# Two message-passing layers over a sparse graph on one core: source nodes in six classes instead of four, finished block by block

**Profiler page.** One profiled execution on the slowest core, in us unless ns is written; L12 is line 12 of the kernel. 1 busy time (PEld: TensorE's weight loads), 2 busy tenths in 40 slices (PEclk: granted clock), 3 DMA queues, 4 the chain that ended last, 5 costly groups with the idle time before them and its releaser, 6 DMA issues.

```text
span 4137.6 us, 16171 instructions
## 1 busy us (share of the span) xinstructions
PE 351.0 (8%) x2106; PEld 316.3 (8%) x2106; DVE 2233.4 (54%) x4217; ACT 112.1 (3%) x203; POOL 3035.1 (73%) x2859
## 2 busy tenths in 40 slices
PE   1100000001000000000000000000000000254445
PEld 1000000000000000000000000000000000244444
DVE  9878889798111441644555873107312440376768
ACT  0000000000000000000000000010000000010101
POOL 7777777777677757777777777777777637777770
PEclk9999999999999999999999999999999999677666
DMA  1222112294122561332332011011101201345453
GB/s 34 24 41 31 21 26 30 44 27 31 30 44 26 126 114 16 108 87 76 107 92 61 9 31 28 11 30 34 36 26 38 74 13 38 94 125 132 126 127 105
DMA packets 451224, 235.29 MB, mean 57 GB/s; under 512 B 335515, under 2 KB 408590, under 8 KB 449962
## 3 DMA queue, kind: packets, MB, share of 16 engines
q1 hardware_dynamic: 267344, 95.48, 11.6%
q0 software_dynamic: 93200, 74.29, 10.8%
q10 hardware_dynamic: 90570, 64.49, 6.6%
HBM read 132.91 MB, written 110.93 MB: 59 GB/s over the span
## 4 chain that ended last, share of the span: by engine, by line
POOL 38%; issue 15%; DVE 12%; DMA 4%; PE 2%; SPq 1%; POOLq 1%; DVEq 0%; ACT 0%
POOL arena L836 19%; POOL x_d L849 8%; POOL arena L827 6%; POOL arena L844 3%; DMA hist_d<-arena 2%; DVE arena L1908 2%; DVE arena L1905 2%; POOL arena L895 2%; PE ps_all L1098 2%; DVE ps_all L1699 1%; DVE ps_all L1702 1%; DVE arena L1706 1%; DMA arena<-m_d 1%; SPq L714 1%; DVE arena L1922 1%
## 5 line engine op out<-in xcount | busy, mean ns | idle before, releaser
L836 POOL DMA_INDIRECT arena<-tab_d,arena x783 | 827.4, 1057 | 267.6 <-issue 238.2
L768 POOL DMA_INDIRECT arena<-in_x_dram,arena x784 | 820.5, 1047 | 261.3 <-issue 255.0
L1699 DVE TENSOR_TENSOR ps_all<-arena 128x288 f32<-128x288 f32 (+8 forms) x110 | 126.5, 1150 | 973.0 <-DMA arena<-tab_d,arena 571.6
L827 POOL DMA_INDIRECT arena<-rec_d,e_idx x434 | 481.4, 1109 | 151.3 <-issue 134.4
L895 POOL DMA_INDIRECT arena<-x_d,arena x392 | 437.7, 1117 | 123.5 <-issue 123.5
L849 POOL DMA_INDIRECT x_d<-arena x323 | 324.2, 1004 | 153.1 <-issue 98.1
L1098 PE MATMUL ps_all<-arena 128*128 128x128 f32 x1176 | 233.8, 387 | 274.4 <-DVEq L1912 274.4
L1098 PEld LDWEIGHTS ps_all<-arena 128*128 128x128 f32 x1176 | 224.1, 296 | 284.4 <-issue 251.8
L1075 PE MATMUL ps_all<-ident,arena 128*128 128x128 f32 x98 | 17.6, 333 | 2524.3 <-DVEq L1880 2524.3
L1075 PEld LDWEIGHTS ps_all<-ident,arena 128*128 128x128 f32 x98 | 13.5, 170 | 2527.7 <-issue 2462.7
L844 POOL DMA_INDIRECT arena<-hist_d,arena x131 | 140.7, 1074 | 43.8 <-issue 39.6
(11 more groups left out here) (237 smaller groups left out, 1444.5 us busy)
## 6 DMA issues: line engine op xcount, KB each, us to landing
x_d<-arena ACTq DMA_DIRECT2D x48, 520.0 KB, 2.9
arena<-x_d SPq DMA_DIRECT2D x48, 520.0 KB, 4.2
arena<-in_x_dram,arena POOLq DMA_INDIRECT x784
rec_d<-arena ACTq DMA_DIRECT2D x14, 896.0 KB, 10.3
arena<-tab_d,arena POOLq DMA_INDIRECT x783
arena<-in_x_dram ACTq DMA_DIRECT2D x48, 256.0 KB, 2.8
out_dram<-arena ACTq DMA_DIRECT2D x48, 256.0 KB, 2.4
tab_d<-arena SPq DMA_DIRECT2D x9, 1120.0 KB, 4.4
```

Of the source, the lines that this page charges most:

```text
L768: nc.gpsimd.indirect_dma_start(hidden[h][:, c, a * C:(a + 1) * C], None, x, bass.IndirectOffsetOnAxis(ap=gx[:, a, g * GC + c:g * GC + c + ...
L827: nc.gpsimd.indirect_dma_start(rec[:, c, :], None, rec_d, bass.IndirectOffsetOnAxis(ap=e_idx[:, c:c + 1], axis=0), bounds_check=ROWS - 1, ...
L836: nc.gpsimd.indirect_dma_start(rec[:, c, 0:C], None, tab_d[it], read_index(c), bounds_check=P * HC - 1, oob_is_err=False).then_inc(s_round ...
L1699: done.inc(V.tensor_tensor(rise(n, at), ends_of(col, n, at), own[:, 0:n, :], ALU.subtract))
```

**Timings so far.**

- median of 3 runs: 4143.27 us (4142.44 to 4147.1)
- the profiled execution: 4139.38 us, span 4137.6
- busy: POOL 3035.1 us (73%), DVE 2233.4 (54%), PE 351.0 (8%), ACT 112.1 (3%)
- DMA: 235.29 MB, mean 57 GB/s
- a store of BR's table tab_d (page part 6): 1120 KB, 4.4 us to landing
- mean granted TensorE clock: 0.953

**Task.**

```python
def step(f, _):                                        # layer 0, ten times
    up = jnp.maximum(f[edge_dst] - f[edge_src], 0.0) * sqrt_w
    inf_norm = jax.ops.segment_max(up, edge_src, num_segments=n)
    return (f + jnp.maximum(inf_norm, 0.0), None)
...
msg = (feat * (out_deg ** (-0.5))[:, None])[src] + edgeFeat   # layer 1
rst = jax.ops.segment_sum(msg, dst, num_segments=N) @ weight
rst = rst * (in_deg ** (-0.5))[:, None] + bias
...
x = _layernorm(x + _L0_gnn_ref(x, edge_weight, src, dst, 10), axis=-1)
x = _layernorm(x + _L1_gnn_ref(x, edge_attr_32, weight, bias, src, dst), axis=-1)
```

**Change tried.** Six classes: A is split by how many ends are active. AR1 and AU1 hold nodes with exactly one active end and at most three edges, AR2 and AU2 the others with active ends or over three edges; B keeps those without, of at most three edges. In AR1 and AU1 the active end is layer 0, so only that layer is gathered in the rounds and in the history; the other layers stay as recorded. AU's finish and scatters go by block. Layer 1 has 13 groups of 28 and one each of 16 and 12, and SP loads up to four superblocks' windows ahead of the message store. Single-column layers are handled in one instruction in the subtraction and the weighting. The semaphores of publications and rounds are split by class.

```diff
-AR, BR, AU, BU = range(4)
-CAPS = [[58, 20, 5, 1, 1, 1, 1], [70, 11, 2, 1, 1, 1, 1], [89, 31, 7, 1, 1, 1, 1], [106, 17, 2, 1, 1, 1, 1]]
+AR1, AR2, BR, AU1, AU2, BU = range(6)
+SMALL = 3
+CAPS = [[52, 14, 3], [6, 6, 3, 1, 1, 1, 1], [70, 11, 2], [80, 22, 4], [10, 10, 4, 1, 1, 1, 1], [105, 17, 2]]
...
+GROUPS = [k * DEGS + d for k in range(CLASSES) for d in (range(1, DEGS) if k in (AR2, AU2) else range(SMALL))]
+LAYERS = [k * DEGS + d for k in range(CLASSES) for d in range(len(CAPS[k]))]
...
+SIZES = [28] * 13 + [16, 12]
...
-BLOCK_COLS = 21
+BLOCK_COLS = 20
...
+        gathered = caps[:1] if k == AU1 else caps
...
-                for n in supers[:1]:
+                for n in supers[:4]:
                     load_windows(n)
                 store_messages(g)
                 if g + 3 < NGE:
                     load_attr(g + 3)
-                for n in supers[1:]:
+                for n in supers[4:]:
                     load_windows(n)
...
             def round_of(it):
-                for c in range(COL0[AR], COL0[AR] + COLS_OF[AR]):
...
+                for k, n in ((AR2, COLS_OF[AR2]), (AR1, CAPS[AR1][0])):
+                    for c in range(COL0[k], COL0[k] + n):
...
-                for col, n, at in block_layers(b):
+                for col, n, at in gathered_layers(b):
...
+            for k in (AR1, AR2, BR, BU):
+                records(k, 0, COLS_OF[k])
+            fillers = [(k, c) for k in (AU1, AU2) for c in range(COLS_OF[k])]
             for it in range(HIST):
...
+                for k in (AR1, BR):
+                    pool.wait_ge(s_tab[k], (1 + it) * 16)
                 round_of(it)
...
             for b in range(5, len(UN_BLOCKS)):
                 history(b)
-            pool.wait_ge(s_made, 4)
-            new_rows(AU)
...
+            for b, (k, lo, hi) in enumerate(UN_BLOCKS):
+                pool.wait_ge(s_made, 4 + b)
+                new_rows(k, lo, hi)
...
-                for col, n, at in layers:
-                    done.inc(V.tensor_tensor(rise(n, at), ends_of(col, n, at), own[:, 0:n, :], ALU.subtract))
+                steps = [(col, n, at, own[:, 0:n, :]) for col, n, at in layers if n > 1]
+                single = layers[len(steps):]
+                if single:
+                    col, _, at = single[0]
+                    steps.append((col, len(single), at, own[:, 0:1, :].to_broadcast([P, len(single), C])))
+                for col, n, at, base in steps:
+                    done.inc(V.tensor_tensor(rise(n, at), ends_of(col, n, at), base, ALU.subtract))
...
             for it in range(1, ITERATIONS):
-                v.wait_ge(s_round, it * COLS_OF[AR] * 16)
...
+                v.wait_ge(s_round[AR2], it * COLS_OF[AR2] * 16)
+                iterate_class(AR2)
+                v.wait_ge(s_round[AR1], it * CAPS[AR1][0] * 16)
+                iterate_class(AR1)
                 if it < HIST:
                     v.sem_inc(s_ahead, 1)
                 background(it)
-            finish(AR)
-            begin(AU)
...
+            finish(AR1, AR2)
+            begin(AU1)
+            begin(AU2)
+            before = None
...
                 v.sem_inc(s_hwant[h], 1)
-            finish(AU)
+                if before:
+                    before.end()
+                before = Finish(k, lo=lo, hi=hi)
+                before.begin()
+            before.end()
```

More of the change, by code:

```diff
@@ L23 @@
 FAR = 1 << 20
-AR, BR, AU, BU = range(4)
-CAPS = [[58, 20, 5, 1, 1, 1, 1], [70, 11, 2, 1, 1, 1, 1], [89, 31, 7, 1, 1, 1, 1], [106, 17, 2, 1, 1, 1, 1]]
-COL0 = [sum(sum(c) for c in CAPS[:k]) for k in range(4)]
+AR1, AR2, BR, AU1, AU2, BU = range(6)
+CLASSES = 6
+SMALL = 3
+CAPS = [[52, 14, 3], [6, 6, 3, 1, 1, 1, 1], [70, 11, 2], [80, 22, 4], [10, 10, 4, 1, 1, 1, 1], [105, 17, 2]]
+COL0 = [sum(sum(c) for c in CAPS[:k]) for k in range(CLASSES)]
+GROUPS = [k * DEGS + d for k in range(CLASSES) for d in (range(1, DEGS) if k in (AR2, AU2) else range(SMALL))]
+LAYERS = [k * DEGS + d for k in range(CLASSES) for d in range(len(CAPS[k]))]
+NGR = CLASSES * DEGS
+READ_AT = {AR1: 0, AR2: CAPS[AR1][0], BR: CAPS[AR1][0] + CAPS[AR2][0]}
+UNREAD_AT = {AU1: 0, AU2: CAPS[AU1][0], BU: 0}
 COLS_OF = [sum(c) for c in CAPS]
@@ L32 @@
 NEAR = 8
-GE = 28
+SIZES = [28] * 13 + [16, 12]
+GE = max(SIZES)
 WINDOW = 3
@@ L78, in unread_blocks @@
 def unread_blocks():
-    caps, blocks, lo = CAPS[AU], [], 0
-    while lo < caps[0]:
-        hi = lo
-        while hi < caps[0] and sum(max(0, min(c, hi + 1) - lo) for c in caps) <= BLOCK_COLS:
-            hi += 1
-        blocks.append((lo, hi))
-        lo = hi
+    blocks = []
+    for k in (AU1, AU2):
+        caps, lo = CAPS[k], 0
+        gathered = caps[:1] if k == AU1 else caps
+        while lo < caps[0]:
+            hi = lo
+            while hi < caps[0] and sum(max(0, min(c, hi + 1) - lo) for c in gathered) <= BLOCK_COLS:
+                hi += 1
+            blocks.append((k, lo, hi))
+            lo = hi
     return blocks
@@ L101, in resnorm_gnn @@
     XW = 2 * C + 1
-    HC = CAPS[AR][0] + CAPS[BR][0]
+    HC = CAPS[AR1][0] + CAPS[AR2][0] + CAPS[BR][0]
     assert HC == P
@@ L111, in resnorm_gnn @@
     NODES = P * RUN
-    NGE = NC_ // GE
-    GROUP_E = P * GE
+    NGE = len(SIZES)
+    COL_OF = [sum(SIZES[:g]) for g in range(NGE + 1)]
+    EDGE_OF = [P * c for c in COL_OF]
+    WHOLE = SIZES.count(GE)
+    PARTS = [[(lo, min(lo + 16, n)) for lo in range(0, n, 16)] for n in SIZES]
+    assert COL_OF[NGE] == NC_ and SIZES == sorted(SIZES, reverse=True) and all(n % 4 == 0 for n in SIZES)
+    assert max(len(parts) for parts in PARTS) == 2
     WIN_E = P * WINDOW
@@ L212, in resnorm_gnn @@
         wide_b = early.take([2 * SIDE + 2 * HALO])
-        counts = early.take([4 * DEGS, SIDE])
-        before_counts = Room(early.at - 4 * DEGS * SIDE, early.at)
+        counts = early.take([len(GROUPS), SIDE])
+        before_counts = Room(early.at - len(GROUPS) * SIDE, early.at)
         dst_h = before_counts.take([SIDE + 2 * HALO], I32)
@@ L480, in block_layers, with gathered_layers @@
             return found
-        PUT_ORDER = [BR, BU, AR, AU]
-        PUT_COLS = {k: CAPS[k][0] for k in range(4)}
+        def gathered_layers(b):
+            return block_layers(b)[:1] if UN_BLOCKS[b][0] == AU1 else block_layers(b)
         def lresd_of(h, n):
@@ L1376, in _ @@
             step(V.tensor_scalar(group_off, group_off, -1.0, None, ALU.add))
[L1377 to L1378 removed]
+            starts, caps = {}, {}
+            for k in range(CLASSES):
                 at = COL0[k]
[L1380 to L1382 removed]
+                for d, c in enumerate(CAPS[k]):
+                    starts[k * DEGS + d] = at * P
+                    caps[k * DEGS + d] = c * P
                     at += c
[L1385 removed]
+            step(V.memset(region_h, 0.0))
+            for r in LAYERS:
                 step(V.tensor_scalar(region_h[:, r:r + 1], region_n[:, r:r + 1], -1.0, float(caps[r]), ALU.mult, ALU.add))
@@ L1761, in norm_steps, with finish @@
+            def finish(*ks):
+                f = Finish(*ks)
+                f.begin()
+                f.end()
             def norm_steps(u, np_, target, n):
@@ L1794, in iterate_class @@
                 iterate(k, 0, layers_of(k, 0, CAPS[k][0]), ends_of)
-            stored = Count(s_tab, 32)
-            begin(AR)
-            iterate_class(AR)
+            for k in (AR1, AR2):
+                begin(k)
+                iterate_class(k)
             v.sem_inc(s_ahead, 1)
@@ L1842, in _ @@
                 background(it)
-            finish(AR)
-            begin(AU)
-            for b, (lo, hi) in enumerate(UN_BLOCKS):
+            finish(AR1, AR2)
+            begin(AU1)
+            begin(AU2)
+            before = None
+            for b, (k, lo, hi) in enumerate(UN_BLOCKS):
                 h = b % 2
-                layers = block_layers(b)
-                landed = sum(sum(n for _, n, _ in block_layers(q)) for q in range(h, b + 1, 2))
+                layers, gathered = block_layers(b), len(gathered_layers(b))
+                landed = sum(sum(n for _, n, _ in gathered_layers(q)) for q in range(h, b + 1, 2))
                 v.wait_ge(s_hgot[h], landed * 16)
```

388 lines of the change are left out of this document (214 added, 174 removed).

**Outcome.** Change in run time: -7.9%.

The changed kernel takes 3819.1 us (3816.49 to 3820.78, four runs), the kernel before 4145.19 (4142.44 to 4147.76, four runs) on the same chip: a ratio of 0.9214, 95% interval 0.92 to 0.9229. The profiled execution took 3820.78 us with a span of 3819.0, 318.6 less than the 4137.6 of before. The forecast was 3833, with 3812 to 3853 as its own range.

What follows compares the result with a forecast made beforehand. The prediction took POOL's issue of indirect DMAs as the bound; its stage gains, 0 + 19.7 + 183.3 + 86 + 18 = 307 us, off the profiled 4139.38 gave 3832, forecast as 3833. Own range 3812 to 3853, stated range 3800 to 3880.

Steps and rivals of the forecast that it cites:

- C: Nine rounds of gathers with fillers: 141 fewer gathers at 1.30 us, stalls left as they were, 183.3 us gained.
- D: History gathers and scatters: 23 fewer gathers, POOL's waits of 55.0 and 4.2 us gone, 3 us stalls added; 86 us gained.
- A: Gathering edge ends beside DVE's sorting, to 1100 us: added DVE steps cost nothing, DVE having 43.4 us to spare.
- B: Record gathers and BR's iterations before the first round: three records fewer, shorter iterations; first round 19.7 us earlier.
- so its wait stays the later event: Before the first round: POOL's records end about 11 us earlier too, so POOL still waits for BR's last store.
- Rival 1: In the rounds: DVE sets the pace, only 6 us being left in one round; 3858 to 3888 us, chance 12%.
- rival 5: In the rounds: constant ends still gathered, or fillers miss covering the chain by 15 us or more; about 3900, 2%.
- rival 2: Stage of history gathers and scatters: DVE's two-input instructions stall POOL fully, 37 us instead of 3; 3867 us, chance 8%.
- E: Layer 1: early window request and smaller last groups shorten the tail by 20.3 us, stalls take 2.6 back; 18 us gained.
- Rival 3: Layer 1: the early request quickens gathers, 561 us falling toward 510; 3782 us, chance 5%.

Runs made afterwards that it cites:

- run 3: Changed kernel with all of AR1's columns, constant ends included, gathered again in every round: 4012.48 us, 202.6 slower.
- run 9: Changed kernel with tables cut closer to this input and 14 layer-1 groups of 28, 37 indirect DMAs fewer: 3766.23 us, 43.7 faster.
- run 1: Changed kernel with POOL's first round waiting again until all nine of BR's tables are stored: 3832.68 us, 22.8 slower.
- run 2: Kernel before with one number changed, so the first round waits only for AR's table and BR's first: 4112.63 us against 4138.71.
- run 4: Changed kernel with AU's 134 record gathers all issued ahead of the first round instead of between rounds: 3910.08 us, 100.2 slower.
- Run 5: Changed kernel with AU finished in one piece and its new rows' scatters behind the last block: 3884.72 us, 74.8 slower.
- run 6: Changed kernel with only the first layer-1 message window asked for early, smaller last groups kept: 3844.06 us, ratio to before 0.9289.
- run 7: Changed kernel with 14 layer-1 groups of 28, early window request kept: 3809.39 us, ratio to before 0.9203.
- run 8: Changed kernel with both layer-1 edits undone, late windows and 14 groups of 28: 3829.96 us, ratio to before 0.9256.
- the measure: Changed kernel run unedited on one of the experiments' chips, as base for the other runs: 3809.93 us, ratio to before 0.9209.
- run 11: Changed kernel with 60 one-input tensor_scalar instructions added on VectorE in layer 1's first 12 groups: 3808.16 us, 1.8 faster.

**Why the prediction was right, and where it was off.**

**The bound.** Right: the forecast took the count of POOL's DMAs as the measure of C and D, and runs 3 and 9 give 1.297 and 1.29 us for each one added or taken away in stage C, where the sum had 1.30.

**A.** Right. DVE still waits before its next step (53.0 us in the trace after); the added steps cost nothing.

**B, the step that failed: "so its wait stays the later event".** The forecast made BR's iterations shorter and put the first round near 1525, taking for granted that POOL would go on waiting for BR's last store. The split of the semaphores stands in the diff and in the list of changes, and no term of the sum asks what it does to this wait. In the kernel before, that wait was one count over nine stores of BR and one of AR, and the first round reads only the first table; split by class, the wait of round 0 asks for one store of each, and these had landed long before. Of the extra 21.2 us run 1 returns 22.8 in the median, and run 2 shows the same gain in the kernel before. The steps that the forecast did price were near: an iteration of BR is 1.6 us shorter (starts 22.70 us apart instead of 24.31, six of them averaged) where it had 1.75. With the wait put back, POOL waits 23.5 us; added to 1504.2 that is 1528, near the 1525 forecast.

**C.** 178.0 for 183.3. The count was right, 141 fewer at 1.30. The stall, left as it was in the sum, did not move beyond what traces differ by: 1267.0 - 914 x 1.30 = 79 us before (the forecast's "about 77" is this figure) and 81 in run 2; 1089.0 - 773 x 1.30 = 84 after, and 78 to 82 in the other traces with the same rounds; 82 in run 3 with 153 gathers more. So most of the 5 us short of the forecast lies in this one trace. The tight rounds came out as forecast: DVE waited 17.3 us (forecast 15) before the second of them, about 7 (forecast 6) before the first, and POOL never waited. Rival 1, DVE as the pace, is out, but it was near: 9 us of spare fillers, 7 on DVE. Two figures of the forecast are wrong and changed nothing: the fillers grow by 3 / 8 x 1.30 = 0.5 us a round, not 1.0, and rival 5's eight rounds of 15 us or more are 120 us, 3953 or more instead of 3900 (run 4, which lays the chain bare, loses 118 in the gaps).

**D.** 82.9 for 86. Run 5 shows the mechanism and its size: 74 us in the trace. Its rival is out, and so is the price of the prediction's rival 2, a full stall beside DVE: the scatters' mean went from 1004 to 1020 ns, and stage D's excess over 1.30 per DMA from 12.4 (661.8 - 59.2 - 454 x 1.30) to 18.6, 6 more where the forecast had 3 and the bound 37. The mechanism of rival 2 is there all the same: a scatter that starts inside a two-input instruction is held to its end, as a gather is (last section). Only 25 of the 323 started so, 18 before, and a mean over all of them, from which the forecast took its 3 us, hides the few that are held.

**E.** 16.8 for 18, from two sizes that were off in opposite ways: the tail gained 23.1 (99.8 to 76.7; forecast 20.3), the gathers lost 6.3 (561.1 to 567.4; forecast 2.6). Runs 6 to 8 part the edits, which the forecast had not done: the early request does it all, the smaller groups nothing. One trace does not tell these terms to a microsecond: in run 2's trace, of the kernel before with this stage unedited, the tail is 101.9 and the gathers 563.3. Rival 3, faster gathers, is out: in no run with early windows are they shorter than in run 8. By runs 6 to 8 the small groups lengthen them by about 3 us and the early request by 1 (4.1 together, 566.7 for 562.6). The held gathers account for it: what the 392 take beyond 0.997 us each adds up to 47.2 us in run 8, 49.2 in run 7, 50.2 in run 6 and 52.0 in the measure. These sizes are near to what traces differ by where this stage is unedited (564.8 to 567.4 for the gathers).

The lock rule: the Trainium skill, page "SBUF — State Buffer", section "Who interferes with whom", says that a DVE instruction with two SBUF inputs contends with a GpSimd instruction that reads SBUF, and that one with a single input does not, outside the two-port modes, in which DVE takes the port pair that the two share. The trace after agrees, for gathers and for scatters (counts in the last section): all 219 and 25 that started inside a two-input instruction were held, none of the 196 and 56 inside one with at most one input in SBUF (`tensor_scalar` apart). It also says that `tensor_scalar` can enter such a mode, and that whoever issues first then blocks the other for the whole instruction. Run 11 agrees: its `tensor_scalar` took 638 ns for as many elements as the 1103 of the other, and gathers that started inside it were held to its end. A slow one of 128x3360 took 3.65 us, 1.09 ns an element of a row where run 11's took 0.71, and held none of the three gathers that started inside it (1.00 us each, trace after, line 1786). The section says "for the whole instruction" of the two-port modes; the prediction put it on two inputs too, and the traces bear that out.

**What to carry to other kernels.**

When a diff splits a counted semaphore, list what each wait asked for before and asks for after: a count shared by several producers waits for the sum, and the split can remove a wait that no line of the change mentions (26 us here, there for one changed number). Where one engine issues all transfers, price a removed one at its undisturbed duration plus issue gap, and leave the stalls with the engine that causes them. Undo paired edits singly: of the two at the end of layer 1 only one did anything, and the other would have cost 14 us alone.

**What the runs showed of the hardware.**

A gather or scatter on POOL that starts while VectorE is inside an instruction with two tensors of SBUF as inputs is held until that instruction ends. From stage B on in the trace after, 219 gathers started at least 0.06 us into such an instruction with 0.2 us or more of it left; all of them ended 0.86 to 0.88 us after its end, the one at 1513.35 after 2.57 us. Of scatters 25 started so, and all ended 0.85 to 0.87 us after it. Where the second input was in PSUM, or there was only one (`tensor_scalar` apart), 196 gathers and 56 scatters took 0.98 to 1.01 us. One gather and one scatter of that trace, each after the instruction it started in:

```profile
1512.56 2.50 DVE L1761 TENSOR_TENSOR ps_all<-arena 128x2240 f32<-128x2240 f32 x1 [15.51 <-DMA hist_d<-arena]
1513.35 2.57 POOL L867 DMA_INDIRECT arena<-tab_d,arena  x1 [0.30 <-issue]
...
2722.69 0.82 DVE L1841 TENSOR_TENSOR arena<-arena,bias_b 128x640 f32<-128x640 f32 x1
2722.86 1.51 POOL L880 DMA_INDIRECT x_d<-arena  x1 [0.31 <-issue]
```

A `tensor_scalar` with one input held a gather too where it ran at 0.6 to 0.8 ns an element of a row (run 11, and lines 1786 and 1877), and did not at 1.09. So the stall of a stage hangs on VectorE's instructions and on where gathers happen to start, not on how many gathers there are.
